# Moving mask units, first masks, statistics and split multiplications in a three-layer graph-attention kernel

### What is the reference?

```python
mask = adj.astype(float32) + eye(n) > 0
h = relu(layernorm(x)); r = h
for l in range(3):
    s = leaky(r @ aw[l, :d] [:, None] + (r @ aw[l, d:])[None, :] + ab[l], 0.2)
    p = softmax(where(mask, s, -inf))
    h = layernorm(r + p @ r) * g1[l] + beta1[l]
    r = layernorm(h + gelu(h @ W1[l] + b1[l]) @ W2[l] + b2[l]) * g2[l] + beta2[l]
x = x + r
h = relu(layernorm(x)); Wh = h @ W
e = where(adj == 0, -1e9, leaky(Wh @ a1 [:, None] + (Wh @ a2)[None, :], 0.2))
out = x + elu(softmax(e) @ Wh)
```

### What was edited?

It moves work between engines and between places in their programs; what is computed stays the same. Units of the "late" steps begin in block 13 in place of 12, those of step 5 behind the last block, and two row maxima of step 0 share block 18. At the start VectorE makes six of the first eight masks in place of four, GpSimd two; ScalarE shifts four masks ahead of a weight cast, and GpSimd's sum of biases waits for the last shift column. A low half of a weight piece, and the score products of steps 0 and 1, leave the end of the step. In step 5, and at the end of steps 0 and 23, units stand between the last statistics. Step 23's statistics of the last graph get other blocks. In the steps 29 and those that prepare the last layer the transposed low half comes earlier. In every feed-forward step the first hidden product stands behind two of the products of the last aggregation, in place of four.

```diff
--- before.py
+++ after.py
@@ -86,7 +86,7 @@
 RB_CARRY = {0, 30, 31}
 CARRY = {0} | {k for k in range(1, STEPS) if is_gat(k - 1) or k in VERY_LATE}
 GAT_FFN_LATE = {5}
-LATE_SCORES = GAT_FFN_LATE | {0, 1} | {k for k in RAW_AT if k + 1 not in VERY_LATE}
+LATE_SCORES = GAT_FFN_LATE | {k for k in RAW_AT if k + 1 not in VERY_LATE}
 SUM_AT = {k if k in GAT_FFN_LATE else k + 1: g for k, g in GAT_AT.items() if g < 7}
 
 MAX_FE = {2: (0,), 3: (1,), 4: (2,), 5: (3,), 6: (4,), 7: (5,), 8: (6,), 9: (7,)}
@@ -94,23 +94,24 @@
 MAX_GX = {2: (0, 1), 3: (2, 3), 4: (4, 5), 5: (6, 7)}
 MAX_FD = {3: (0, 1), 4: (2,), 5: (3, 4), 6: (5,), 7: (6, 7)}
 MAX_FL = {7: (0, 1), 8: (2, 3), 9: (4,), 10: (5,), 11: (6,), 12: (7,)}
-MAX_FV = {14: (0,), 15: (1, 2), 16: (3,), 17: (4, 5), 18: (6,), 19: (7,)}
+MAX_FV = {14: (0,), 15: (1, 2), 16: (3,), 17: (4, 5), 18: (6, 7)}
 MAX_FG = {18: (0,), 19: (1, 2), 20: (3,), 21: (4, 5), 22: (6,), 23: (7,)}
 MAX_GE = {3: (0,), 4: (1, 2), 5: (3, 4), 6: (5, 6), 7: (7,)}
 MAX_AHEAD = {20: (0,), 21: (1, 2), 22: (3,), 23: (4,), END: (5, 6, 7)}
 RAW_LATE = {0: 0, 23: 2}
+RAW_STATS = {0: (0, 2, 4, 6), 23: (2, 3, 5, 6)}
 RAW_SCORES = {0: {4: (0, 1), 7: (2, 3), 8: (4,), 9: (5,), 10: (6,), 11: (7,)},
-              23: {6: (0,), 7: (1,), 8: (2,), 9: (3,), 10: (4, 5), 11: (6, 7)}}
+              23: {6: (0,), 7: (1,), 8: (2, 3), 9: (4,), 10: (5, 6), 11: (7,)}}
 ALL8 = tuple(range(NT))
 ALL16 = tuple(range(2 * NT))
 TO12 = tuple(range(12))
 
 UNITS_FE = {11: (0, 1), 12: (2,), 13: (3,), 14: (4, 5), 15: (6,), 16: (7,), 17: (8,), 18: (9, 10), 19: (11,),
             20: (12,), 21: (13, 14), 22: (15,)}
-UNITS_FL = {12: (0, 1), 13: (2,), 14: (3,), 15: (4, 5), 16: (6,), 17: (7,), 18: (8, 9), 19: (10,),
+UNITS_FL = {13: (0, 1), 14: (2, 3), 15: (4, 5), 16: (6,), 17: (7,), 18: (8, 9), 19: (10,),
             20: (11,), 21: (12, 13), 22: (14,), 23: (15,)}
 UNITS_FV = {19: (0, 1), 20: (2, 3), 21: (4, 5), 22: (6, 7), 23: (8, 9), END: (10, 11)}
-UNITS_FG = {23: (0, 1), END: (2, 3, 4, 5, 6, 7)}
+UNITS_FG = {END: (0, 1, 2, 3, 4, 5, 6, 7)}
 UNITS_FC = {10: (0, 1), 11: (2, 3), 12: (4, 5), 13: (6, 7), 14: (8, 9), 15: (10, 11, 12), 16: (13, 14, 15)}
 MAX_TA = {1: (0,), 2: (1, 2), 3: (3, 4), 4: (5,), 5: (6,), 6: (7,)}
 SHIFT_TA = {4: (0, 1), 5: (2, 3), END: (4, 5, 6, 7)}
@@ -132,7 +133,7 @@
 SHIFT_F8 = {7: (0,), 8: (1,), 9: (2,), 10: (3,), 12: (4, 5), 13: (6, 7)}
 SHIFT_FL = {10: (0, 1), 11: (2, 3), 13: (4,), 14: (5,), 15: (6,), 16: (7,)}
 SHIFT_FV = {17: (0, 1), 18: (2, 3), 20: (4, 5), 21: (6, 7)}
-SHIFT_FG = {21: (0, 1), 22: (2, 3), END: (4, 5, 6, 7)}
+SHIFT_FG = {21: (0, 1), 23: (2, 3), END: (4, 5, 6, 7)}
 SHIFT_FC = {6: (0, 1), 7: (2,), 9: (3,), 10: (4,), 11: (5,), 12: (6,), 13: (7,)}
 SHIFT_GE = {6: (0, 1), 7: (2, 3), END: (4, 5, 6, 7)}
 SHIFT_GA = {0: (0, 1), 1: (2, 3), 2: (4, 5), 3: (6, 7)}
@@ -752,14 +753,20 @@
                 if k > 0 and not is_gat(k - 1):
                     tail(k - 1)
                 low_first = not (k + 1 in VERY_LATE and raw is not None)
-                if not low_first:
+                if not low_first and k == 0:
                     for j in range(NT // 2):
-                        if k > 0:
-                            ln_rstd(LN1, i, j)
                         ln_rstd(LNR, raw, j)
                         self_edges(raw, 2 * j)
-                        if k == 0:
-                            ln_rstd(LN1, i, j)
+                        ln_rstd(LN1, i, j)
+                        self_edges(raw, 2 * j + 1)
+                elif not low_first:
+                    for j in range(NT // 2):
+                        ln_rstd(LN1, i, j)
+                        if j < 3:
+                            ln_rstd(LNR, raw, j)
+                        if j == 2:
+                            ln_rstd(LNR, raw, 3)
+                        self_edges(raw, 2 * j)
                         self_edges(raw, 2 * j + 1)
                 else:
                     for j in range(NT // 2 - 1):
@@ -873,14 +880,14 @@
             constants()
             for j in range(NT // 2):
                 ln_rstd(LNR, 0, j)
-            for t in range(HT):
+            for t in range(6):
                 self_edges(0, t)
-            for t in range(HT, NT):
+            for t in range(6, NT):
                 pool.wait_ge(adj0_ready[t // 2], 16)
                 pool.tensor_scalar(nm[:, 0, t, :], adj0[:, t, :], 0.0, NOEDGE, op0=ALU.is_equal, op1=ALU.mult)\
                     .then_inc(nm_done, 1)
                 self_edges(0, t)
-            pool.wait_ge(max_done, 8)
+            pool.wait_ge(cc_done, 2)
             biases()
             gat_weight()
             for k in range(STEPS):
@@ -1045,8 +1052,8 @@
                     if k in HALF_CARRY:
                         for u in carried(k).get(t, ()):
                             exps(k, u)
-                    if raw is not None and k + 1 in VERY_LATE and t - RAW_LATE[k] in (1, 3, 5):
-                        normalise_pair(LNR, raw, (t - RAW_LATE[k]) // 2)
+                    if raw is not None and k + 1 in VERY_LATE and t - 1 in RAW_STATS[k][:3]:
+                        normalise_pair(LNR, raw, RAW_STATS[k].index(t - 1))
                     if t in (4, 6):
                         ht_high(k, t // 2 - 2)
                     if t == 6:
@@ -1061,7 +1068,7 @@
                 for n in range(NF):
                     if n != 2:
                         gelu(k, n)
-                    if k in RAW_LATE and n == RAW_LATE[k] // 2:
+                    if k in RAW_LATE and n == 0:
                         normalise_pair(LNR, raw, 3)
                     if n == 1:
                         ht_high(k, 2)
@@ -1121,9 +1128,12 @@
                     elu(g, 3)
                     if k < 29:
                         normalise_pair(LNG, gat, 0)
+                    else:
+                        gat_pair(gat, 0)
                     elu(g, 4)
                     shifts(k, 4)
-                    gat_pair(gat, 0)
+                    if k < 29:
+                        gat_pair(gat, 0)
                     normalise_pair(LNG, gat, 1)
                     elu(g, 5)
                     shifts(k, 5)
@@ -1170,9 +1180,9 @@
                 c = slice(kd * FF, (kd + 1) * FF)
                 act.activation(wb[:, 0, c], nm2.bitcast(f32)[:, c], ACT.Identity, bias=zero1[:, 0:1],
                                scale=g1s[:, 0, kd:kd + 1]).then_inc(w0_hi, 1)
-            act.activation(wb[:, 2, :], nm2.bitcast(f32)[:, 2048:4096], ACT.Copy, scale=W_SCALE).then_inc(w0_hi, 1)
             for it in range(HT):
                 shifted_mask(0, it)
+            act.activation(wb[:, 2, :], nm2.bitcast(f32)[:, 2048:4096], ACT.Copy, scale=W_SCALE).then_inc(w0_hi, 1)
             for u in range(NT):
                 exps(0, u)
             for it in range(HT, NT):
@@ -1487,7 +1497,7 @@
                     constants(q)
                 mask_rows(q, tabs["row"].get(END, ()))
                 for u in tabs["units"].get(END, ()):
-                    if k not in GAT_FFN_LATE or u > 5:
+                    if k not in RAW_LATE and (k not in GAT_FFN_LATE or u > 5):
                         score(q, u)
 
             def unit_scores(k, at):
@@ -1498,8 +1508,8 @@
             def raw_part(k, raw, at):
 
                 d = at - RAW_LATE[k]
-                if d in (0, 2, 4, 6):
-                    raw_statistics(raw, d // 2)
+                if at in RAW_STATS[k]:
+                    raw_statistics(raw, RAW_STATS[k].index(at))
                 if 0 <= d < NT:
                     edges(raw, d)
                 for t in RAW_SCORES[k].get(at, ()):
@@ -1512,6 +1522,8 @@
                 for t in range(NT):
                     if k in (1, 2) and t == 2:
                         bias_add(k)
+                    if k == 1 and t == 2:
+                        piece_low(1, 1)
                     if t in (4, 6):
                         ht_low(k, t // 2 - 2)
                     if t == 7:
@@ -1532,6 +1544,8 @@
                         gat_edges(gat)
                 g_low(k, 1)
                 for n in range(NF):
+                    if gat is not None and early and n in (5, 7, 9, 11):
+                        gat_low(gat, (n - 5) // 2)
                     if n > 1 and (n > 2 or k in GAT_FFN_LATE):
                         g_low(k, n)
                     if k == 0 and n == 1:
@@ -1584,18 +1598,16 @@
                         else:
                             if n in (0, 2, 4, 6):
                                 raw_statistics(raw, n // 2)
-                            if k in (3, 7) and 1 <= n <= 8:
-                                edges(raw, n - 1)
+                            if k in (3, 7) and 3 <= n <= 10:
+                                edges(raw, n - 3)
                             if k not in (3, 7) and n in (1, 3, 5, 7):
                                 edges(raw, n - 1)
                                 edges(raw, n)
-                            if n >= 8:
-                                scores(RAW_STEP[raw], n - 8)
```

(27 more changed lines are left out.)

### What does the profiler show before the change?

One profiled execution on the slowest core, in us unless ns is written; L12 is line 12 of the kernel. 1 busy time (PEld: TensorE's weight loads), 2 busy tenths in 40 slices (PEclk: granted clock), 3 DMA queues, 4 the chain that ended last, 5 costly groups with the idle time before them and its releaser, 6 DMA issues.

```text
span 2379.3 us, 41322 instructions
## 1 busy us (share of the span) xinstructions
PE 2234.9 (94%) x14575; PEld 1695.6 (71%) x14575; DVE 1891.4 (79%) x5049; ACT 1574.4 (66%) x2454; POOL 1142.0 (48%) x2124
## 2 busy tenths in 40 slices
PE   5989999998999999999999999999998999999988
PEld 4566676776767777777777778677776777667677
DVE  7877679767788888888888888888877877767785
ACT  5657566666576776676767676767756666666765
POOL 6434246464174553554555443645544444334643
PEclk9999999999999999999999999999999999999999
DMA  6311112011130112210211102301131010011000
GB/s 221 125 45 57 42 47 97 5 59 47 52 115 2 45 52 88 75 36 11 97 59 60 45 24 75 111 6 45 50 103 63 1 45 10 6 41 27 19 24 30
DMA packets 68309, 128.56 MB, mean 54 GB/s; under 512 B 15069, under 2 KB 55297, under 8 KB 65030
## 3 DMA queue, kind: packets, MB, share of 16 engines
q1 hardware_dynamic: 68102, 125.92, 15.7%
HBM read 111.21 MB, written 14.69 MB: 53 GB/s over the span
## 4 chain that ended last, share of the span: by engine, by line
PE 60%; DVE 21%; ACT 8%; POOL 5%; issue 4%; DMA 1%; POOLq 0%; SPq 0%; DVEq 0%; ACTq 0%
PE OB L1741 40%; PE FBB L1741 12%; PE RB L1741 4%; DVE pw L1329 4%; DVE mj L1305 3%; DVE gT L1343 3%; ACT nms L960 3%; PE TH L1741 2%; DVE st L1196 2%; ACT pw L943 2%; DVE junk L1247 1%; ACT FBB L932 1%; PE TH L1788 1%; POOL rs L685 1%; DVE nm L1354 1%
## 5 line engine op out<-in xcount | busy, mean ns | idle before, releaser
L1741 PE MATMUL OB<-xx,pw 128*128 128x257 f32 x4096 | 943.9, 385 | 11.0 <-DVE xc L1223 8.1
L1741 PEld LDWEIGHTS OB<-xx,pw 128*128 128x128 f32 x4096 | 765.4, 191 | 136.2 <-DVE xc L1223 13.9
L1741 PE MATMUL FBB<-hT,wb 128*128 128x512 f16 x2304 | 560.0, 381 | 16.6 <-DVE gT L1343 15.6
L1741 PE MATMUL OB<-wb,gT 128*128 128x256 f16 x4608 | 567.4, 274 | 5.2 <-DVE gT L1343 5.0
L1741 PEld LDWEIGHTS OB<-wb,gT 128*128 128x128 f16 x4608 | 450.5, 98 | 133.7 <-DVE gT L1343 8.6
L680 POOL TENSOR_SCALAR ve<-mv 128x2 f32<-128x2 f32 x256 | 60.6, 237 | 946.6 <-DVE mv L1199 938.4
L932 ACT ACTIVATE FBB<-FBB,wc 128x512 f32<-128x512 f32 x384 | 252.1, 656 | 246.7 <-PE FBB L1741 246.3
L1343 DVE TENSOR_TENSOR gT<-FBB,gT 128x512 f16<-128x512 f32 x384 | 262.7, 684 | 191.5 <-ACT gT L937 190.2
L1741 PEld LDWEIGHTS FBB<-hT,wb 128*128 128x128 f16 x2304 | 214.3, 98 | 225.9 <-DVE gT L1343 24.2
L943 ACT ACTIVATE pw<-pw,sj 128x512 f32<-128x512 f32 x512 | 334.7, 711 | 58.9 <-DVE pw L1329 58.4
L707 POOL TENSOR_TENSOR xc<-xc,gb 128x256 f32<-128x256 f32 x384 | 292.8, 762 | 44.0 <-ACT xc L907 42.8
(11 more groups left out here) (148 smaller groups left out, 2375.1 us busy)
## 6 DMA issues: line engine op xcount, KB each, us to landing
wb<-w_scratch SPq DMA_DIRECT2D x19, 2048.0 KB, 7.8
adjst<-in_adj SPq DMA_DIRECT2D x56, 512.0 KB, 3.8
xx<-in_x SPq DMA_DIRECT2D x16, 512.0 KB, 5.6
nm<-in_L_gnn_W SPq DMA_DIRECT2D x6, 1024.0 KB, 8.1
gb<-in_L_gnn_g SPq DMA_DIRECT2D x48, 128.0 KB, 2.7
adjst<-in_x SPq DMA_DIRECT2D x6, 1024.0 KB, 10.8
out_x<-adjst SPq DMA_DIRECT2D x48, 128.0 KB, 1.7
pw<-in_adj SPq DMA_DIRECT2D x4, 1024.0 KB, 10.2
```

The lines of the kernel that those rows point to most:

```text
L1741: return pe.matmul(o, lhsT, rhs, start=first, stop=last)
```

### How long did it take before?

| what | value |
|---|---|
| median of 3 timed runs | 2385.7 us (2384.79 to 2389.38) |
| the profiled execution | 2381.08 us, span 2379.3 us |
| TensorE (PE) busy | 2234.9 us, 94% |
| VectorE (DVE) busy | 1891.4 us, 79% |
| ScalarE (ACT) busy | 1574.4 us, 66% |
| GpSimd (POOL) busy | 1142.0 us, 48% |
| granted clock of TensorE, mean | 0.991 |
| PE busy in 0 to 50 us, 50 to 100 us, 100 to 150 us, 150 to 200 us | 20.71, 46.44, 40.73, 46.66 us |
| PE busy in 500 to 600 us, 1700 to 1800 us, 2320 to 2380 us | 89.92, 90.69, 51.78 us |

### Did it help?

Change in run time: -1.1%.

The changed kernel takes 2359.12 us (median of 4 runs, 2357.84 to 2360.63) where the kernel before took 2385.98 us (median of 4). The ratio is 0.9885, with a 95% interval of 0.9868 to 0.9903: 27 us faster, 23 to 31 us by the interval. The profiled execution took 2360.63 us, its span is 2358.9 us. Instructions on TensorE are the same 14575, busy for 2232.7 us, so nothing was taken from its work; its idle time went from 144 to 126 us.

A forecast was written before the change was run, and what follows sets the result against it. TensorE, busy for 94% of the span, was taken as the bound, with only 144 us idle to win. Gains 3.5 + 10 + 2 + 2 + 4 = 21.5 us, less 6, left 15.5 us: 2370 us, range 2360 to 2380.

The forecast's parts named there:

- Nine waits for the last row maximum, 22.2 us, of which about half goes: TensorE's waits for a last row maximum: units a block later win 10 us, the rest given back where VectorE is late.
- the clock: Hidden products after such a wait took 2.21 us against 1.29; fewer waits may keep the clock up, 2 us in all.
- the give-back: Delayed units meet a busy VectorE at the step's end, mostly in step 5: 6 us taken off the gains.
- The low half: The forecast's only low half was a weight piece's, 1.19 us at step 0's end; none for the last layer's transposed tile.
- The start, 3.5 us: Start of the kernel: two masks moved to VectorE and GpSimd's sum later start the first scores 3.5 us sooner.
- The last graph's rows held TensorE for 3.9 us and the split product for 5.4 us, half of each counted as gain: Last graph's normalised rows and step 29's split product: half of each wait counted as won, 4 us together.
- The end of step 0, 2 us: End of step 0: a weight piece's low half, 1.19 us, and two score products leave the chain, 2 us won.
- the split product of step 29, 2 us: Step 29: half of TensorE's 5.4 us wait counted as won, within 4 us shared with the last graph's rows.
- The way to the other side: Seven changed steps each wait 2 us more than saved, new last-aggregation order wins nothing: near 2392 us; slower by over 0.2%: 0.03.

### Why was the prediction right on the side and too small in the sum?

**The main cause.** The change is 27 us faster because TensorE, which is busy for 94% of the span, lost its waits for work that stood too early in its program or too late in VectorE's. The largest part is the units moved behind the last row maximum: alone, this took the kernel from 2386.7 to 2371.6 us, 15.1 us. The second is VectorE's subtraction for the transposed tile of the last layer, put ahead of another in six steps: 13.5 us alone, 6.3 us as the last part added to all others. The start alone gave 3.4 us (1 to 7 by its interval). The new blocks of step 23's statistics lost 6.3 us. These single effects, 15.1 + 13.5 + 3.4 - 6.3, make 25.7 us of the 27.6 between 2386.7 and 2359.1. That they nearly add up is no proof: with 6.3 us for the subtraction, as when it comes last, they make 18.5. Between a trace of the kernel before and one of the changed kernel, 2388.4 and 2358.9 us long, idle time of TensorE fell by 19.8 us and its busy time, for the same 14575 instructions, by 9.7 us. Against a shorter trace of the kernel before, 2379.3 us, they fell by 18.2 and 2.2 us. So 18 to 20 us are waits, and the rest is products that ran at the full clock more often.

**"Nine waits for the last row maximum, 22.2 us, of which about half goes": right, but the clock and the give-back were mis-sized; this is the step of the prediction that failed first.** All nine waits went. With only the units moved, TensorE's idle time fell by 10.3 us against one trace of the kernel before and 11.9 us against another, and its waits for low halves rose from some 21 to 31 us; so half of the idle time came back, as forecast. But the prediction gave 2 us to the clock and then took 6 us off for units that crowd at the ends of steps, which leaves 6 us for this part. It measured 15.1: 10 to 12 us of idle time as in the sum, up to 5 us of clock in place of 2 ((1 - granted clock) x span fell from 27.3 to 22.2 us), and nothing more taken back in place of 6. In steps 25, 26 and 27 each wait was 2.7 us. Moving the units made these steps 2.3, 3.3 and 3.1 us shorter than in an execution in which the clock fell to 1.2 GHz after each wait, and 0.6, 1.6 and 1.6 us shorter than in one in which it stayed up: in step 26 the next six hidden products took 1.88 us and the next twelve products 2.77 us where it fell, against 1.46 and 1.47 us where it did not. With the units moved, the clock of these steps is 1.00 in place of 0.98. The crowding that the 6 us were taken off for is seen in step 5: with only the units moved its wait of 3.9 us turned into one of 2.74 us for a low half and others for scores, and the step was 0.2 us shorter; in the changed kernel it is 2.2 us shorter. In the changed kernel step 3 is crowded too: its wait of 1.6 us for a row maximum is gone, its waits for low halves rose from 3.1 to 5.2 us, and it is 0.9 us longer than before; it also got other blocks for its edges and scores, and which of the two did it was not tried.

**The trace read for the prediction was a lucky one.** Its execution took 2381.08 us while the timed ones had a median of 2386, and none of them was as short (the shortest took 2381.96). A second trace of the same program is 9.1 us longer with the same waits, 22.2 us for row maxima in both. Its mean granted clock is 0.9886 against 0.9912, which is worth up to 6.3 us of the 9.1; the rest is open. Between this second trace and the changed kernel there are 29.5 us, up to 11.9 us of it clock and 17.6 us or more something else. The prediction subtracted gains seen in one trace from a median, and missed what that trace did not show. In four traces that all have the three waits of 2.7 us in steps 25 to 27, the clock fell after none of them, after all three, and twice after one. The Trainium skill, "TensorE: Matmul & The Clock Gate", section "Part 1: The HAM clock gate", has the gate's periods running free of the kernel's start, so that the same kernel meets them elsewhere in each run. By that, the same wait costs extra in some executions only; the four traces agree.

**"The low half": a term left out.** The sum had no entry for the subtraction moved ahead in steps 8, 12, 16, 20, 24 and 28, although the waits of the transpositions for it, 6.6 us in six times, stood in the list of TensorE's waits before. Step 8 has a wait of 0.96 us before its second transposition that is gone with this part alone, and steps 8, 12, 16 and 20 are 1.14 to 1.15 us shorter each. With 0.7 us in step 24 and 1.7 us in step 28 that is 7 us of work. The rest of its 13.5 us, when it is the only change, goes with the clock: the mean granted clock went from 0.9886 to 0.9925, up to 9.6 us of span, and of the 16.6 us between these two traces 6.2 us are idle time and 10.4 us busy time. When the part came last, the changed kernel's clock was 0.9933 without it and 0.9935 with it, and it was worth 6.3 us, about the work alone. Why the clock kept up so much better with this part alone, at places that it does not touch too, was not settled; a shift of the program against the gate's own periods would do it and is only argued.

**"The start, 3.5 us": right in the median, within a wide interval.** The first aggregation started 3.4 us sooner in the changed kernel, 3.56 us with this part alone, and the kernel took 3.4 us less. The trace shows 1.6 us of it given back in the first aggregation, which was not foreseen; its idle time is 2.2 us less than in the longer trace of before. The interval is too wide to tell 2 us from 3.4, so that the median meets the forecast may be luck.

**"The last graph's rows held TensorE for 3.9 us and the split product for 5.4 us, half of each counted as gain": wrong in sign for the first.** (Half of each is 4.65 us; the sum had 4.) The wait of 3.93 us did go, but the statistics sooner made ScalarE, which works in program order, wait for GpSimd with the raw tiles ahead of the hidden input, for 4.69 and 8.02 us. TensorE then stood 1.78 and 5.36 us, and the products after it ran at the low clock, 2.72 us for what takes 1.46. (Those after the old wait did so too, 2.56 us, but over steps 23 and 24 the granted clock was 0.97 in the changed kernel and 0.99 with the old blocks.) With step 23 as it was, the changed kernel takes 2352.8 us, 6.3 us less. This loss is also why the changed kernel stayed within 1 us of the forecast range of 2360 to 2380 us: gains that the sum lacked and a loss that it had as a gain offset each other in part. The step that failed looked at the wait that the change ends and not at what stands behind the moved statistics on the two other engines.

**"The end of step 0, 2 us" and "the split product of step 29, 2 us"** were not run by themselves. At the start of step 2 the changed kernel is 5.4 us ahead of before's second trace, the start alone 1.1 and the units alone 2.0 us; 2.3 us are left for the end of step 0 and 1, if the parts add. TensorE's waits of 3.9 and 2.3 us for scores at the start of step 1 are gone and its clock is 1.00 there in place of 0.96, so that step 1 is 6.8 us shorter; step 0 is 4.8 us longer. The forecast fits the difference, and how much of it is clock is open. In step 29 the wait of 5.4 us fell to 1.5, a new one of 3.3 us came, and steps 28 to 30 together took 178.7 us, where the subtraction moved alone gave 178.0 us; so no gain of step 29's own order shows.

**The first hidden product behind two products of the last aggregation** was given no price, and has none: steps 4, 9, 13, 17 and 21, which nothing else touches, are as long as before within 0.03 us.

**The way to the other side**, ends of steps crowded by 2 us each, did not happen in the sum; where waits came back, in step 5 with only the units moved and in step 3 of the changed kernel, they cost what was won there and, in step 3, 0.9 us more.

### What carries over to other kernels?

In a program bound by TensorE, look at each wait in its list, the small ones that recur with each layer too, and ask whether the waiting instruction can stand one block later or the awaited one a block sooner: nine waits of 1.6 to 3.9 us were worth 15.1 us, with the clock that came back with them, and six of 0.5 to 2.2 us were worth 6.3 to 13.5 us. Before an engine is given a statistic sooner, follow its result through every engine in program order: one wait of 3.93 us ended, two others of 1.78 and 5.36 us came, and the kernel was 6.3 us slower for it. Compare medians with medians: the single trace was 9 us off another of the same program, though its waits were the same.

### What did the runs show of the hardware?

After an idle stretch of 2.7 us in an otherwise full TensorE the granted clock fell to its lower level in one execution and stayed up in another, and the price was 1.5 to 1.7 us in a step of 82 us. At the start, an operation of VectorE's shift, 128 x 4 elements, took 1.67 us while GpSimd's sum ran, from the timeline of the kernel before:

```profile
36.07 1.80 POOL L861 TENSOR_TENSOR xc<-xc 128x768 f32<-128x768 f32 x1 [1.34 <-DVE M L1305]
```

In the changed kernel, where the sum starts behind the shift, the same operation took 0.16 us. The Trainium skill, "SBUF — State Buffer", section "Who interferes with whom", says that a VectorE instruction with two inputs in SBUF contends with a GpSimd instruction that reads SBUF, and calls the ports that they share an exclusive lock. The operation has two such inputs, and the rows agree: it ends 0.02 us after GpSimd's sum (36.22 + 1.67 against 36.07 + 1.80).
